# A decoder layer: the first attention's output product with stationary values, transposed back, and two operations of VectorE in another order

## What was changed

The product of probabilities and values now keeps the values as the stationary operand (128x64, two heads side by side in two groups of 64 columns) and streams the masked weights, so that bank 2 holds the output feature-major. ScalarE copies the bank to `oT`, in storage that `Sm` had, and four TensorE transposes bring it back token-major into bank 2, where the old readers find it. On TensorE these transposes stand behind the second set of `b_sum`; on ScalarE the square of the output moves behind `p_v` and `b_x2T`. TensorE's `a_decay` now precedes `a_onT`. On VectorE the lower part of the split of x1T (`split_bank`) now precedes the retention norm `b_normed`. The semaphore for `qxP` goes, since the following instruction of the same engine signals `qxT`, and the FFN norm's semaphore is merged with an earlier one.

```diff
             def a_out(i):
                 pe.wait_ge(s_PT, 2 * i + 2)
                 pe.wait_ge(s_Hv, i + 1)
                 for g in range(KK):
-                    for hh in range(2):
-                        m, m1 = (slice(c * D + g * P + hh * MA, c * D + g * P + (hh + 1) * MA) for c in range(NC))
-                        mm(narrow(2, g, 0, hh), PT[:, hh, 2 * g * P:(2 * g + 1) * P], vs[:, m], start=True, stop=True, skip_group_check=True)
-                        mm(narrow(2, g, 1, hh), PT[:, hh, (2 * g + 1) * P:(2 * g + 2) * P], vs[:, m1],
-                           start=True, stop=False, skip_group_check=True)
-                        last = mm(narrow(2, g, 1, hh), paT[:, g, 1, :], Hv[:, m], start=False, stop=True, skip_group_check=True)
-                last.then_inc(s_Op, 1)
+                    for n in range(3):
+                        for hh in range(2):
+                            c = min(n, 1)
+                            m = slice((c if n < 2 else 0) * D + g * P + hh * MA, (c if n < 2 else 0) * D + g * P + (hh + 1) * MA)
+                            value = Hv[:, m] if n == 2 else vs[:, m]
+                            weight = paT[:, g, 1, :] if n == 2 else PT[:, hh, (2 * g + c) * P:(2 * g + c + 1) * P]
+                            last = mm(bank[2][MA * hh:MA * (hh + 1), (2 * g + c) * P:(2 * g + c + 1) * P], value, weight,
+                                      start=n < 2, stop=n != 1, skip_group_check=True)
+                last.then_inc(s_OTp, 1)
+
+            def a_outT(i):
+                transposes(bank[2], oT, s_oT, i + 1, s_Op, chunk_major=False)
...
@@ TensorE, step
                 if b is not None:
                     b_sum(b, UNITS[1])
+                if a is not None:
+                    a_outT(a)
...
-                if a is not None:
-                    a_onT(a)
-                if p is not None:
+                else:
                     a_decay(p)
+                a_onT(a)
                 if late:
                     ffn_up(0, 0)
...
@@ ScalarE
+            def a_outT(i):
+                act.wait_ge(s_OTp, i + 1)
+                activation(oT, bank[2][:], ACT.Copy).then_inc(s_oT, 1)
...
@@ ScalarE, step
                 if c is not None:
                     b_x2(c)
                 if a is not None:
-                    a_square(a)
+                    a_outT(a)
                 if p is not None:
                     p_v(p)
                 if c is not None:
                     b_x2T(c)
+                if a is not None:
+                    a_square(a)
                 if b is not None:
                     b_retT(b)
...
@@ VectorE, step
                 if b is not None:
                     rope_k(b)
+                if b is not None:
+                    split_bank(x1T, 5, s_x1Th, b, s_x1T)
                 if c is not None:
                     b_normed(c, 4)
-                if b is not None:
-                    split_bank(x1T, 5, s_x1Th, b, s_x1T)
                 if a is not None:
                     a_softmax(a)
```

More of the change, by code:

```diff
@@ L113, in decoder_kernel @@
     mx, Zs, ms, zz, rn = (sb(n, [P, NC * HA]) for n in ("mx", "Zs", "ms", "zz", "rn"))
-    PT = Sm
+    PT, oT = Sm, Sm[:, 2, :]
     Hv = sb("Hv", [P, D])
@@ L194, in decoder_kernel @@
     s_PTp, s_PT, s_Hvp, s_Hv = sem("PT_psum"), sem("PT_masked"), sem("Hv_psum"), sem("Hv")
-    s_Op, s_osq, s_ms, s_rn0, s_rn, s_on = sem("O_psum"), sem("O_sq"), sem("O_ms"), sem("rn_var"), sem("rn"), sem("O_normed")
+    s_OTp, s_oT, s_Op, s_osq, s_ms, s_rn0, s_rn, s_on = sem("O_transposed_psum"), sem("O_transposed"), sem("O_psum"), sem("O_sq"), sem("O_ms"), sem("rn_var"), sem("rn"), sem("O_normed")
     s_onTp, s_onT, s_Yp, s_yA = sem("onT_psum"), sem("onT"), sem("Y_psum"), sem("yA")
@@ L204, in decoder_kernel @@
     s_gz, s_gt, s_gate = sem("gate_z"), sem("gate_tanh"), sem("gate")
-    s_qxTp, s_kxTp, s_qxT, s_qxP, s_kxT = sem("qxT_psum"), sem("kxT_psum"), sem("qxT"), sem("qxP"), sem("kxT")
+    s_qxTp, s_kxTp, s_qxT, s_kxT = sem("qxT_psum"), sem("kxT_psum"), sem("qxT"), sem("kxT")
     s_Stp, s_St = sem("state_psum"), sem("state")
@@ L219, in decoder_kernel @@
     s_bnF, s_mvF, s_rsF, s_xo = sem("bnF"), sem("mvF"), sem("rsF"), sem("xo")
-    s_vf = sem("varF_eps")
     def logit_bank(n):
@@ L534, in b_scores @@
                     pe.wait_ge(s_kxT, i + 1)
-                    pe.wait_ge(s_qxP, i + 1)
                     after(pe, s_rgT, i)
@@ L706, in step @@
                     b_k(a)
-                if a is not None:
-                    a_onT(a)
-                if p is not None:
+                else:
                     a_decay(p)
+                a_onT(a)
                 if late:
                     ffn_up(0, 0)
-                elif a is not None:
+                else:
                     b_k(a)
@@ L738, in _ @@
             p_qk(1, 6, Wq2, s_qp)
+            a_outT(0)
             p_qk(1, 5, Wk2, s_kp)
             b_k(0)
+            a_decay(1)
             a_onT(0)
-            a_decay(1)
             forget(7)
@@ L840, in p_v @@
                 act.wait_ge(s_vp, i + 1)
-                after(act, s_Op, i)
+                after(act, s_OTp, i)
                 activation(vs[:], bank[0][:], ACT.Copy).then_inc(s_v, 1)
@@ L952, in b_qxT @@
                 for par in range(2):
-                    last = activation(qxP[:, :, :, par, :].rearrange("p g c t -> p (g c) t"), qp, ACT.Copy,
+                    activation(qxP[:, :, :, par, :].rearrange("p g c t -> p (g c) t"), qp, ACT.Copy,
                                       scale=Parity[:, par:par + 1])
-                last.then_inc(s_qxP, 1)
                 activation(qxT[:], bank[b].rearrange("p (g c t) -> p g c t", g=KK, c=NC)[:, :, 1, :],
@@ L1106, in _ @@
             split_c(0)
-            a_square(0)
+            a_outT(0)
             p_v(1)
             p_tanh(1, 6, s_qp, s_thq, s_k, 1)
+            a_square(0)
             p_tanh(1, 5, s_kp, s_thk, s_q, 2)
@@ L1233, in a_mask @@
             def a_mask(i):
-                after(dve, s_Op, i)
+                after(dve, s_OTp, i)
                 dve.wait_ge(s_w_a, 2 * 16)
@@ L1676, in ffn_rstd @@
                 pool.wait_ge(s_mvF, 4 * (n + 1))
-                rstd(rsF[:], mvF[:, :, 1], Eps, 4, s_vf, s_rsF, n)
+                rstd(rsF[:], mvF[:, :, 1], Eps, 4, s_va, s_rsF, B + n)
             i = B - 1
@@ L1695, in _ @@
                 pool.wait_ge(s_mvF, 4 * (NT - 1) + t + 1)
-                rstd(rsF[:, t:t + 1], mvF[:, t:t + 1, 1], Eps, 1, s_vf, s_rsF, NT - 1 + t)
+                rstd(rsF[:, t:t + 1], mvF[:, t:t + 1, 1], Eps, 1, s_va, s_rsF, B + NT - 1 + t)
 def shape_constants():
```

## The program it belongs to

```python
x = layernorm(x + gated_slot_attention(x))   # 4 heads, 64 slots, 64 values a head
x = layernorm(x + retention(x, ctx))         # 16 heads of 16, gated, group norm
x = layernorm(x + ffn(x))                    # 256 -> 1024 -> 256, gelu

# the first attention, token by token (ge = exp(g), s = 1 - ge)
hk = hk * ge + k * s;  p = softmax(q * scale @ hk)
hv = hv * ge + s * v;  o = p @ hv
o  = o * rsqrt(mean(o * o) + eps) * g_norm_w   # over each head
y  = o @ Wo
```

## The kernel as it stood

| what | value |
|---|---|
| time, median of 3 runs | 409.98 us (409.93 to 409.99) |
| profiled execution | 410.76 us, its span 409.0 us |
| busy share of the span | PE 94%, DVE 74%, ACT 54%, POOL 44% |
| chain that ended last, by engine | PE 47%, DVE 17%, issue 15%, POOL 14%, ACT 6% |
| one loop step, from one split of x1T to the next | 158.63 to 192.93 us: 34.3 us |
| ScalarE, one 128x512 bank read and written | 0.60 us |
| the product's 24 instructions, one step | issued 173.5 to 176.2 us |

### One profiled run, no edit

One profiled execution on the slowest core, in us unless ns is written; L12 is line 12 of the kernel. 1 busy time (PEld: TensorE's weight loads), 2 busy tenths in 40 slices (PEclk: granted clock), 3 DMA queues, 4 the chain that ended last, 5 costly groups with the idle time before them and its releaser, 6 DMA issues.

```text
span 409.0 us, 8977 instructions
## 1 busy us (share of the span) xinstructions
PE 383.3 (94%) x3416; PEld 342.8 (84%) x3416; DVE 304.5 (74%) x558; ACT 222.0 (54%) x400; POOL 178.1 (44%) x147
## 2 busy tenths in 40 slices
PE   8889977999999999999999999968979999999994
PEld 7779876988888899798889889857878798989894
DVE  4676796689788968978978896889746658575555
ACT  5987648646356454555634645463445346474550
POOL 1024263184465458248545535823391347140223
PEclk9999989999999999999999999989998999999998
DMA  7756110010001001011000102100000000101011
GB/s 235 223 157 223 28 51 2 27 51 2 2 26 51 0 27 51 0 26 51 0 0 26 51 0 103 52 2 2 0 2 0 2 2 6 48 0 53 1 53 51
DMA packets 9320, 17.25 MB, mean 42 GB/s; under 512 B 1360, under 2 KB 3792, under 8 KB 8912
## 3 DMA queue, kind: packets, MB, share of 16 engines
q1 hardware_dynamic: 9296, 16.92, 12.6%
HBM read 14.82 MB, written 2.10 MB: 41 GB/s over the span
## 4 chain that ended last, share of the span: by engine, by line
PE 47%; DVE 17%; issue 15%; POOL 14%; ACT 6%; POOLq 0%; DVEq 0%; ACTq 0%
PE bank L471 11%; PE bank L625 10%; PE bank L618 9%; POOL rr L1592 5%; PE bank L412 4%; PE bank L343 3%; DVE work_c L1313 3%; POOL rn L1567 2%; PE bank L549 2%; POOL x1b L1582 2%; PE bank L566 2%; DVE work_a L1261 1%; POOL rsA L1571 1%; DVE qTs L1180 1%; DVE work_b L1313 1%
## 5 line engine op out<-in xcount | busy, mean ns | idle before, releaser
L1123 ACT ACTIVATE hid<-bank,B 128x512 f32<-128x512 f32 x32 | 22.0, 688 | 33.7 <-PE bank L618 33.5
L625 PE MATMUL bank<-W2h,hidh 128*128 128x256 f32 x128 | 36.9, 288 | 0.3 <-DVE hidl L1165 0.2
L625 PE MATMUL bank<-W2l,hidh 128*128 128x256 f32 x128 | 36.4, 284 | 0.0
L625 PE MATMUL bank<-W2h,hidl 128*128 128x256 f32 x128 | 36.3, 284 | 0.0
L1313 DVE TENSOR_TENSOR work_c<-bank,Mask 128x512 f32<-128x512 f32 x48 | 30.2, 681 | 7.5 <-PE bank L549 7.5
L1165 DVE TENSOR_TENSOR hidl<-hid,hidh 128x512 fp32r<-128x512 f32 x32 | 23.5, 751 | 15.4 <-ACT hidh L1125 15.3
L885 ACT ACTIVATE x<-x1b,nmB,rsB 128x256 f32<-128x256 f32 x16 | 8.7, 593 | 36.5 <-POOL nmB L1574 36.5
L1562 POOL TENSOR_TENSOR cTl<-cT,cTh 128x512 fp32r<-128x512 f32 x8 | 10.2, 1276 | 37.7 <-ACT cTh L805 37.7
L625 PEld LDWEIGHTS bank<-W2h,hidh 128*128 128x128 f32 x128 | 24.5, 191 | 2.2 <-issue 0.9
L618 PE MATMUL bank<-x2Th,W1h 128*128 128x512 f32 x64 | 25.8, 403 | 0.0
L618 PE MATMUL bank<-x2Th,W1l 128*128 128x512 f32 x64 | 25.2, 393 | 0.0
(11 more groups left out here) (231 smaller groups left out, 1395.2 us busy)
## 6 DMA issues: line engine op xcount, KB each, us to landing
work_c<-in_x_feat SPq DMA_DIRECT2D x8, 256.0 KB, 3.0
cT<-in_c_feat SPq DMA_DIRECT2D x8, 256.0 KB, 2.9
xres<-in_x_tok SPq DMA_DIRECT2D x8, 256.0 KB, 2.6
W<-in_w SPq DMA_DIRECT2D x2, 1024.0 KB, 6.4
xTp<-in_x_feat SPq DMA_DIRECT2D x7, 256.0 KB, 2.6
out_rows<-xo SPq DMA_DIRECT2D x3, 512.0 KB, 2.7
work_b<-in_rope SPq DMA_DIRECT2D x1, 1024.0 KB, 5.8
out_rows<-xo SPq DMA_DIRECT2D x4, 128.0 KB, 1.9
```

What stands on the lines that cost most here:

```text
L625: last = mm(down_out(n, t), h[:, f % HR, t * P:(t + 1) * P], w, start=f == 0 and m == 0 and (t % 2 == 0 or not whole), stop=f == NF - 1 an ...
L1123: activation(hid[:, f % HR, :], bank[up_bank(n, f)][:], ACT.Gelu, bias=B1[:, f:f + 1]).then_inc(s_h, 1)
```

## Expected

Steady loop bound almost level by TensorE's in-order stream and a chain through the other engines returning at the x1T split; 1.15 us late less about 0.6, net +0.6 in some five steps, +3, less 0.3: 412.6 us, range 408.0 to 414.8.

## On the chip

Run time went up by 2.7%.

The kernel takes 421.26 us (median, 420.63 to 421.31) against 409.99 us before: a ratio of 1.0272, 95% interval 1.0254 to 1.029. It is 11.3 us slower, where 2.6 us slower was forecast.

What follows compares the result with a forecast made beforehand.

Steps and rivals of the forecast that it cites:

- The shorter product gives nothing: TensorE, steady loop: product halved, an estimated 1.4 us, but TensorE then idles for x2 and the stream resumes at 176.25 as before.
- The attention norm's power on GpSimd 1.15 us late, with no room behind it: GpSimd, steady loop: power starts near 179.9 rather than 178.74; variance, both later powers and first layer norm's root equally late.
- The new order on VectorE takes 0.6 us out of the step: VectorE, steady loop: x1T split ahead of the retention norm takes about 0.6 us out of the road to TensorE.
- Five steps, and 0.3 us back in the prologue and the first full step: Whole kernel: net +0.6 us in some five steps, +3 us; prologue and first full step, without x2, may return 0.3 us.

## Review

### Why the prediction was wrong in size

**The main cause.** A step of the steady loop takes 2.0 us longer (36.3 us against 34.3): 1.3 us through the trip that the first attention's output now makes, and 0.7 us through the new order on VectorE. The output reaches its square later, because it goes through ScalarE's copy and four transposes, and these transposes stand behind the retention sums in TensorE's stream. With VectorE's old order put back the step was 35.61 us, 1.31 us above the kernel before; with the transposes moved ahead of the sums as well it was 34.71. So 0.9 us was the place behind the sums and 0.4 us the trip. With the transposes alone moved ahead the kernel took 413.0 us in place of 421.3; 5.2 us of this are in the loop; the rest lies outside it, where a stretch at the lower clock also fell in another place.

The forecast had a slower kernel right, and one term of its sum with the wrong sign.

**The shorter product gives nothing: right.** The forecast was that TensorE would halve the product and then idle until x2, the second layer norm's output from ScalarE, came. The product fell from 2.9 to 1.5 us (first start to last end), and TensorE waited 1.10 us for x2. ScalarE, still at x2, could not take the product up earlier either. The Trainium skill, "TensorEngine Tiling (Array Packing)", section "Performance Considerations", offers this swap of stationary and streaming operand with two column tiles for a free dimension of 64; the trace agrees, with 24 instructions in 1.5 us.

**The attention norm's power on GpSimd 1.15 us late, with no room behind it: right, a little small.** The forecast let the retention variance and GpSimd's two later powers come as late as this one. It came 1.30 us late, and the variance and the second of those powers 1.3 us late as well.

**The new order on VectorE takes 0.6 us out of the step: wrong in sign, the step that failed.** The forecast put the lower part of the split of x1T (the first layer norm's output, transposed) ahead of the retention norm and counted the norm's 0.6 us as saved. It added 0.7 us: put into the kernel before by itself, the new order raised the loop step from 34.30 to 34.98 us. I had taken the split to be ready well ahead of the norm, since it stood behind it; the rows that I went by show when it began, not when its input was there. But in the trace before, the upper part ended at 192.38 us and GpSimd's second power for the retention norm, on which the norm waits, at 192.29; the two become ready together, and in the changed kernel both come 1.3 us later, because x1 also hangs on the attention norm (split started at 199.42, power ended at 199.29). Going first, the split delays the norm, and with it the gated product on GpSimd. TensorE does start on the split 0.42 us sooner (0.95 us behind that power in place of 1.37), and then loses this in its wait for the gated product.

**A cost that I had not seen: the softmax subtraction waits for GpSimd.** The later gated product pushes GpSimd's next instruction, a subtraction from SBUF, to the instant at which VectorE's softmax subtraction begins: 1.81 us in place of 1.21. TensorE's transposes of the softmax's probabilities then start 6.47 us behind the same power in place of 5.78, and these 0.69 us are the order's cost. With the subtraction reading PSUM, and the new order otherwise alone, it took 0.69 us beside the same GpSimd instruction and the step fell from 34.98 to 34.46 us; with that reading the new order still cost 0.42 us a step (34.46 against 34.04 with the old one), as a later VectorE instruction now waited for GpSimd, 1.26 us in place of 0.68. The trace before already showed the half of it: 1.21 us in the loop, 0.69 us in the prologue, where GpSimd was still.

**Five steps, and 0.3 us back in the prologue and the first full step: wrong.** From its softmax subtraction to the next, the first full step lost 1.31 us, as much as the trip costs the others. There is no x2 there, but in the changed kernel the retention sums wait for VectorE's masks instead (1.10 us of idle TensorE at 72.4 to 73.55), and the transposes stand behind the same sums.

**The sum.** Forecast: five steps of 0.6 us, less 0.3, about +2.6. Measured in the profiled executions: 1.31 in the first full step and 9.75 in the other five, less 0.6 outside, +10.5 us. Had the order's term been +0.7 rather than -0.6, and the first full step counted like the rest, the forecast would have been about 1.15 + 5 x 1.85 = 10.4 us, against 11.06 in these six steps. That it comes so near the total as well is chance: the sum has no term for the last step and what follows it, where the runs with either edit undone differ by 1.2 to 2.5 us.

**What is not settled.** In the last step the new order gains: the kernel before with that order alone takes 410.86 us against 410.57, although its loop steps are 0.7 us longer, and from the last softmax subtraction to the end it is 2.4 us shorter. In the changed kernel the order gains 1.25 us there, about half. The stretches at 1.2 GHz fall in different places of these traces, and no run separates their share from that of the order or of the trip.

### What to carry to other kernels

A faster product is worth what the next instruction in the stream can use of it; if that one waits for another engine, look at what the new layout adds to the consumer's road, and place the added work ahead of whatever in the same stream is not ready or not urgent. Before putting one operation ahead of another, compare the ends of what each waits for: an idle gap in front of the first is of no use to the second if both become ready together. And where a step of some 35 us runs in a loop, a shift of 0.7 us on one engine can make two instructions of other engines collide, so the loop and the last step have to be read separately, each with its granted clock.

### What the runs showed of the hardware

A VectorE instruction that subtracts from a 128x512 tile the maximum of each head, both in SBUF, took 0.69 us alone, 1.21 us when it began in the middle of a GpSimd instruction that reads SBUF, and 1.81 us when it began together with one. In the changed kernel it began at 202.06; GpSimd's instruction ran from 202.04, its next one began at 203.28, and VectorE's ended at 203.87, that is 0.59 us later. By these times it waited for the whole of the other. GpSimd's next instruction in turn took 1.73 us; where VectorE was not in its way, 1.30. With the tile in PSUM the VectorE instruction took 0.69 us under the same overlap. Which one begins first decides who waits: in the last step GpSimd's 2.40 us instruction began 0.04 us before VectorE's in the kernel before, and VectorE's took 2.91 us; with the new order alone it began 0.09 us behind, VectorE's took 0.69 us, and GpSimd's two took 5.61 us together in place of 2.40 and 2.35.

The Trainium skill, "SBUF — State Buffer", section "Who interferes with whom", states that a VectorE instruction with two SBUF inputs contends with a GpSimd instruction that reads SBUF, that the port pair which the two share is an exclusive lock, and that the order of issue decides who blocks. The traces agree: 1.81 us with two operands in SBUF, 0.69 us with one, and the last step as told.
